# Three-part query and key splits by PSUM corrections, and three moves in the first stage

**Profiler page.** One profiled execution on the slowest core, in us unless ns is written; L12 is line 12 of the kernel. 1 busy time (PEld: TensorE's weight loads), 2 busy tenths in 40 slices (PEclk: granted clock), 3 DMA queues, 4 the chain that ended last, 5 costly groups with the idle time before them and its releaser, 6 DMA issues.

```text
span 1002.2 us, 15270 instructions; the slowest of 8 cores (991.8 to 1002.2 us)
## 1 busy us (share of the span) xinstructions
PE 837.0 (84%) x4936; PEld 418.7 (42%) x4936; DVE 665.3 (66%) x1872; ACT 488.5 (49%) x842; POOL 271.6 (27%) x389
## 2 busy tenths in 40 slices
PE   2899899899987889995778778789999889898577
PEld 1552222222242347654544444354646326333335
DVE  5998999899275862164879999954223787774341
ACT  1535566566832542163548888852112454257122
POOL 4511912600021430041126446733001122010130
PEclk9987999999996999996995676769999799799558
DMA  8457103000026400058132520000001521730210
GB/s 236 158 140 210 27 17 90 17 1 1 1 75 173 103 23 1 1 149 208 35 88 79 185 61 2 2 1 1 1 0 41 139 60 43 187 110 2 52 27 11
DMA packets 42228, 69.07 MB, mean 69 GB/s; under 512 B 10398, under 2 KB 30630, under 8 KB 41382
## 3 DMA queue, kind: packets, MB, share of 16 engines
q1 hardware_dynamic: 41326, 67.90, 24.9%
q10 hardware_dynamic: 824, 0.20, 0.1%
HBM read 51.54 MB, written 14.61 MB: 66 GB/s over the span
## 4 chain that ended last, share of the span: by engine, by line
PE 49%; DVE 23%; issue 11%; DMA 7%; ACT 4%; SPq 4%; POOL 2%; ACTq 0%; DVEq 0%; POOLq 0%
PE ps L760 9%; PE ps L736 7%; PE ps L1357 6%; PE ps L1427 5%; PE ps L1388 4%; DVE work L1934 4%; PE ps L1465 3%; PE ps L772 2%; DMA work<-work 2%; DVE work L1896 2%; DVE work L2016 2%; DVE work L1937 2%; PE ps L1436 2%; SPq L1124 2%; PE ps L1391 1%
## 5 line engine op out<-in xcount | busy, mean ns | idle before, releaser
L1775 ACT ACTIVATE work<-ps 128x1024 f32<-128x1024 f32 (+1 forms) x232 | 221.2, 982 | 165.5 <-PE ps L1388 57.5
L1934 DVE TENSOR_REDUCE work<-ps 128x1 f32<-128x512 f32 x320 | 204.4, 684 | 31.0 <-PE ps L1357 30.4
L660 POOL TENSOR_TENSOR work<-work,minus_half 128x2 f32<-128x2 f32 (+1 forms) x36 | 26.1, 725 | 379.2 <-DVE work L885 379.2
L1357 PE MATMUL ps<-work 96*128 96x512 bf16 x320 | 114.1, 416 | 7.7 <-DVE work L1934 5.7
L760 PE MATMUL ps<-work,weights 128*128 128x512 f32 (+1 forms) x224 | 92.6, 575 | 2.7 <-ACT work L801 2.7
L1937 DVE TENSOR_REDUCE work<-ps 128x2 f32<-128x308 f32 x144 | 59.5, 468 | 38.8 <-PE ps L1362 38.7
L911 DVE TENSOR_TENSOR x<-x,ps 128x512 f32<-128x512 f32 (+1 forms) x34 | 21.5, 633 | 95.0 <-PE ps L736 95.0
L772 PE MATMUL ps<-work,weights 128*128 128x512 f32 (+1 forms) x144 | 64.8, 601 | 10.7 <-ACT work L801 8.4
L1427 PE MATMUL ps<-work,v_ones 128*32 128x512 f32 x512 | 69.1, 611 | 3.9 <-DVE work L1896 3.5
L1388 PE MATMUL ps<-work 98*128 98x512 bf16 x256 | 70.0, 390 | 2.6 <-ACT work L1775 2.3
L1357 PEld LDWEIGHTS ps<-work 96*128 96x128 bf16 x320 | 27.9, 100 | 96.6 <-DVE work L1934 75.9
(11 more groups left out here) (147 smaller groups left out, 1460.4 us busy)
## 6 DMA issues: line engine op xcount, KB each, us to landing
q_parts<-work SPq DMA_DIRECT2D x20, 384.0 KB, 2.8
work<-q_parts SPq DMA_DIRECT2D x37, 192.0 KB, 3.6
work<-q_parts SPq DMA_DIRECT2D x37, 128.0 KB, 3.4
k_parts<-work SPq DMA_DIRECT2D x12, 384.0 KB, 2.9
work<-k_parts SPq DMA_DIRECT2D x24, 192.0 KB, 3.6
work<-k_parts SPq DMA_DIRECT2D x24, 128.0 KB, 3.5
work<-q_parts SPq DMA_DIRECT2D x37, 64.0 KB, 3.3
weights<-in_L_xcond_w_ada SPq DMA_DIRECT2D x1, 2304.0 KB, 13.0
```

Of the source, the lines that this page charges most:

```text
L1357: last = nc.tensor.matmul(dst, qs[0:R_PAIRS, j, t * P:(t + 1) * P], k_cols(a, u, R_PAIRS, j, kh * CW, CW), start=True, stop=True)
L1775: nc.scalar.activation(dst, src, ACT.Exp, scale=SCALE).then_inc(exp_done, 1)
L1934: ins_ = nc.vector.tensor_reduce(rows_max[:, j, t, kh:kh + 1], src, AX.X, ALU.max)
```

**Timings so far.**

| what | value |
|---|---|
| measured time, median of 3 (lowest, highest) | 1019.77 us (1009.75 to 1080.89) |
| profiled execution: time, span of the slowest core | 1004.42 us, 1002.2 us |
| spans of the eight cores | 991.8 to 1002.2 us |
| granted TensorE clock, cores | 0.866 to 0.877 |
| busy TensorE / VectorE / ScalarE / GpSimd | 837.0 / 665.3 / 488.5 / 271.6 us |
| chain that ended last, by engine | TensorE 49%, VectorE 23%, issue 11%, DMA 7%, ScalarE 4%, SyncE's queue 4%, GpSimd 2% |

**Task.**

```
L0: x += gate*proj(self_attention(ln(x)*(1+scale)+shift))      # all 1024 keys
    x += proj(cross_attention(ln(x), context, mask)); x += gate*mlp_gelu(modulated ln(x))
L1: x += gate*proj(window_attention(...))                      # windows of 128
    x += gate*proj(topk_cross_attention(...))                  # 16 best of 154 keys
    x += gate*swiglu(...)
L2: x += proj(cross_attention(ada_ln(x), ada_ln(context)))
L3: self attention, cross attention with ln(context), mlp (gelu, tanh)
modulations: silu(cond) @ w_ada + b_ada
q = h @ w_q + b_q ; k = h @ w_k + b_k ; scores = q.k / 4 ; softmax ; @ v
```

**Patch.**

- Split: ScalarE writes the first bf16 part from PSUM; TensorE adds minus that part to the same PSUM bank (a product with minus the identity); VectorE writes the second part from the bank; TensorE takes that off too; ScalarE writes the third. The fp32 copies, the differences and GpSimd's part are gone, and no split is put off. The context's keys are split in the same way.
- The second and third early modulations and the mask go from VectorE to GpSimd.
- The context's transposes move into the first token stage, ahead of the second chunk's values, and its key and value products stand beside score tiles 8 to 31 instead of 0 to 15, each after its tile. SyncE loads unit 1 ahead of storing the context's keys.

```diff
-EARLY_ADA = [(0, 0, 4), (0, 4, 12), (3, 0, 4)]
+EARLY_ADA = [(0, 0, 4), (3, 0, 4), (0, 4, 12)]
 ...
+        def part_stands(it, m, part):
+            lin, sn = it["lin"] + m, it["split"] + m
+            return [(hi_ready, sn + 1), (mid_ready, sn + 1), (lin_free[lin % 4], lin // 4 + 1)][part]
 # sp_token
-                        sp.wait_ge(lo_ready, n + 1)
+                        sp.wait_ge(*part_stands(it, m, 2))
 ...
             if ATTENTION[s][0] == "self":
+                loads.units(1, 2)
                 if s == 0:
                     store_context_keys(sp)
-                loads.other_units()
+                sp.wait_ge(rows_loaded, 16 * (base(s, "maxrow") + 1))
+                loads.units(2, UNITS)
 # pool_token
-                if it["kind"] in ("q", "qkv") and it is not late_split(s):
-                    for m in range(len(it["tiles"])):
-                        pool_split(pool, it, m)
 # pe_token
+            def take_off(it, m, part):
+                lin, sn, w = it["lin"] + m, it["split"] + m, it["tiles"][m][2]
+                pe.wait_ge(mid_ready if part else hi_ready, sn + 1)
+                nc.tensor.matmul(ps[:, lin % 4, 0:w], minus_ident[:, :], split[sn % SPLITS][:, part, 0:w], start=False, stop=True, skip_group_check=True)\
+                    .then_inc(less_mid if part else less_hi, 1)
 ...
                         last.then_inc(lin_full, 1)
+                        if m >= 1:
+                            take_off(it, m - 1, 0)
+                        if m >= 2:
+                            take_off(it, m - 2, 1)
+                    T = len(it["tiles"])
+                    if kind == "q":
+                        take_off(it, T - 1, 0)
+                        if T >= 2:
+                            take_off(it, T - 2, 1)
+                        take_off(it, T - 1, 1)
                     if kind == "qkv":
                         early_spread(n_item)
+                        if context and t0:
+                            context()
 ...
-                        last.then_inc(pair_full, 1)
+                            if t == nt - 1:
+                                last.then_inc(pair_full, 1)
+                            if t == 0:
+                                take_off(it, T - 1, 0)
+                            if t == 1:
+                                take_off(it, T - 2, 1)
+                            if t == 3:
+                                take_off(it, T - 1, 1)
 # act_token
-                        if sn >= 2:
-                            act.wait_ge(mid_ready, sn - 1)
-                        nc.scalar.activation(x32[sn % 2][:, 0:w], ps[:, n % 4, 0:w], ACT.Identity, bias=bias).then_inc(hi_ready, 1)
-                        nc.scalar.activation(split[sn % SPLITS][:, 0, 0:w], ps[:, n % 4, 0:w], ACT.Identity, bias=bias)\
-                            .then_inc(lin_free[n % 4], 1)
+                    def upper(m):
+                        ...
+                        nc.scalar.activation(split[sn % SPLITS][:, 0, 0:w], ps[:, n % 4, 0:w], ACT.Identity,
+                                             bias=split_bias(bname, what, tile)).then_inc(hi_ready, 1)
+                    def lower(m):
+                        ...
+                        act.wait_ge(less_mid, sn + 1)
+                        nc.scalar.activation(split[sn % SPLITS][:, 2, 0:w], ps[:, n % 4, 0:w], ACT.Identity,
+                                             bias=split_bias(bname, what, tile)).then_inc(lin_free[n % 4], 1)
+                    for m in range(T):
+                        upper(m)
+                        if m >= 2:
+                            lower(m - 2)
                     if kind == "qkv":
                         early_spread(n_item)
+                    for m in range(max(0, T - 2), T):
+                        lower(m)
 # dve_split
-                dve.wait_ge(lin_free[n % 4], n // 4 + 1)
-                if sn >= 2:
-                    dve.wait_ge(lo_ready, sn - 1)
-                link(nc.vector.tensor_tensor(xrest[sn % 2][:, 0:w], x32[sn % 2][:, 0:w], split[sn % SPLITS][:, 0, 0:w], ALU.subtract))
-                nc.vector.tensor_copy(split[sn % SPLITS][:, 1, 0:w], xrest[sn % 2][:, 0:w]).then_inc(mid_ready, 1)
+                dve.wait_ge(less_hi, sn + 1)
+                nc.vector.tensor_scalar(split[sn % SPLITS][:, 1, 0:w], ps[:, n % 4, 0:w], split_bias(it["spec"][2], what, tile), None, ALU.add)\
+                    .then_inc(mid_ready, 1)
 ...
-                if late_split(s):
-                    dve_split(dve, late_split(s), link)
 # pe_attention
             for k in range(M):
+                max_tile(0, k)
                 if beside:
                     beside(k)
-                max_tile(0, k)
 # the first attention's beside
+            def context_beside(tile):
+                at = tile - 8
+                ...
+                if at < 0 or at % 3 == 2:
+                    return
+                l, piece = divmod(at - at // 3, 4)
+                ...
+                if piece == 0:
+                    kc_product(l, 0)
+                if piece == 1:
+                    kc_product(l, 1)
+                    kc_take_off(l, 0, 0)
+                if piece == 2:
+                    vc_product(l, 0)
+                    kc_take_off(l, 1, 0)
+                    kc_take_off(l, 0, 1)
+                if piece == 3:
+                    vc_product(l, 1)
+                    kc_take_off(l, 1, 1)
 # gpsimd
+            pool_mask(pool)
 # vector: beside_first_stage
-                if n_items == CONTEXT_AFTER + 2:
-                    early_modulations(1)
-                    early_modulations(2)
```

More of the change, by code:

```diff
@@ L525, in bias_col_head_last, with split_bias @@
             return bias_cols_hl[:, c:c + 1]
+        def split_bias(name, what, tile):
+            return bias_col_head_last(name, tile + (KT if what == "k" else 0))
         def split_uses(s):
@@ L590, in sp_token @@
                 return
-            if ATTENTION[s][0] != "self" and not late_split(s):
+            if ATTENTION[s][0] != "self" and not second_queries(s):
                 wait_stored(sp, first_stored)
@@ L631, in half_tiles, with second_queries @@
             return slice(n * half, n * half + n)
-        def late_split(s):
+        def second_queries(s):
             last = [it for it in order.stages[s] if it["kind"] != "gates"][-1]
             return last if last["kind"] == "q" and last["t0"] else None
[L638 to L651, removed]
         def pool_token(pool, s):
@@ L684, in spread_early, with pe_token @@
             return 0 < n_item < len(items) and items[n_item]["kind"] == "spread" and items[n_item - 1]["kind"] == "qkv"
-        def pe_token(pe, s, attention_tail):
+        def pe_token(pe, s, attention_tail, context=None):
             pe.wait_ge(w_loaded[s % 2], 16 * weight_count[s])
@@ L844, in act_token @@
                     bname = it["spec"][2]
-                    for m, (what, tile, w) in enumerate(it["tiles"]):
+                    T = len(it["tiles"])
+                    def upper(m):
+                        what, tile, w = it["tiles"][m]
                         n, sn = it["lin"] + m, it["split"] + m
-                        bias = bias_col_head_last(bname, tile + (KT if what == "k" else 0))
                         act.wait_ge(lin_full, n + 1)
-                        if sn >= 2:
-                            act.wait_ge(mid_ready, sn - 1)
                         if sn >= SPLITS:
                             act.wait_ge(parts_stored[sn % SPLITS], 16 * (sn // SPLITS))
-                        nc.scalar.activation(x32[sn % 2][:, 0:w], ps[:, n % 4, 0:w], ACT.Identity, bias=bias).then_inc(hi_ready, 1)
-                        nc.scalar.activation(split[sn % SPLITS][:, 0, 0:w], ps[:, n % 4, 0:w], ACT.Identity, bias=bias)\
-                            .then_inc(lin_free[n % 4], 1)
+                        nc.scalar.activation(split[sn % SPLITS][:, 0, 0:w], ps[:, n % 4, 0:w], ACT.Identity,
+                                             bias=split_bias(bname, what, tile)).then_inc(hi_ready, 1)
+                    def lower(m):
+                        what, tile, w = it["tiles"][m]
+                        n, sn = it["lin"] + m, it["split"] + m
+                        act.wait_ge(less_mid, sn + 1)
[5 more added lines that the diff above has]
+                            lower(m - 2)
                     if kind == "qkv":
                         early_spread(n_item)
+                    for m in range(max(0, T - 2), T):
+                        lower(m)
+                    if kind == "qkv":
                         act.wait_ge(pair_full, it["v"])
@@ L860, in act_token, with dve_split @@
                                              pair_view(nt).rearrange("p t (h e) -> p t h e", e=HD), ACT.Copy).then_inc(pair_free, 1)
+                        if context and t0:
+                            context()
```

(150 more changed lines are left out.)

63 lines of the change are left out of this document (14 added, 49 removed).

**Predicted.** Pace was set by score tiles sharing a stretch with context pieces, and by the query stages' split chain. Stage terms summed to minus 3 us; placed a little lower still for the profiled 1004.42 against median 1019.77: 1014 us, range 999 to 1028.

**Outcome.** Run time went up by 1.4%.

Over 20 runs of each kernel the median went from 1012.74 to 1024.78 us (1001.19 to 1080.89 before, 1016.07 to 1037.14 after). The two medians are 12.0 us apart; the ratio, which is taken from fast runs alone, is 1.0144, 95% interval 1.0111 to 1.0177: some 14.6 us of 1012.74.

The account below looks back on a forecast made before the run.

Parts of the forecast that it names:

- the saving of about 3 us of a tile's latency: Every tile's split: removing one ScalarE read, one VectorE pass and the GpSimd pass takes about 3 us off its latency.
- Each query chunk costs about 2.5 us of standing still: TensorE waits for ScalarE, VectorE and ScalarE again after a query chunk: about 2.5 us, twice per wide query stage.
- The stage was put at plus 4: Top-k stage, whose split was already hidden before the change: plus 4 us.
- The window stage gains 4 us, as stores start the loads: Window stage, where stores start the loads: minus 4 us.
- The two cross stages gain 2 us each: Cross stages one and two: plus 5 us for stalls, minus 7 for an earlier store and no late split, minus 2 each.
- The first stage costs 3 us: First stage: maxima about 3 us later, context's corrections add about 3, reductions now hidden give back about 3: plus 3.
- The narrow self stage gains 2 us: Narrow self stage: minus 2 us in the sum.
- The strongest way to the other side: TensorE's new waits fall through in every stage: 27 us, so 1045 us; slower by over 2% had chance 0.05.

**Why the prediction was wrong.**

The forecast was 1014 us for a kernel whose runs then had a median of 1019.77 us, slightly faster. Measured: 1024.78 against 1012.74 us over 20 runs each, a ratio of 1.0144 with an interval of 1.0111 to 1.0177, so slower. That 1024.78 lies within the forecast's range of 999 to 1028 says nothing for its mechanism. What failed are two steps: the saving of about 3 us of a tile's latency, on which the gains of the cross, window and narrow self stages were built, and SyncE's new wait, which had no term in the sum.

**The main cause** is that the split by corrections puts work on TensorE, the engine that sets the pace of a token stage, and makes it stand at the end of each chunk of queries. With the old split put back alone (and with it two early modulations back on VectorE) the kernel took 1.0023 of before, 0.9978 to 1.0068, so about 12 of the 14.6 us are the split's; the intervals leave 6 to 18, and the two modulations were not tried apart from it. In the top-k stage the way from a chunk's products to what follows grew by 2.1 and 2.4 us. With the same corrections, but the second chunk's transposes put ahead of the wait, 1.87 us of the first stand was gone, the three wide query fronts were 1.4 to 2.3 us shorter, and the kernel took 1.0087 of before (1.0053 to 1.0122).

**The second cause** is one line of SyncE's list. The loads of units 2 and 3 wait for unit 0's row in both self attentions, not in the first alone. In the narrow one this put the weights' loads beside the row transfer that TensorE waits for (on one core 5.0 us became 7.1 and the wait 2.2 became 4.2; on the slowest 7.7 and 4.8), and the clock granted in the 8 us afterwards was 0.59 and 0.50, against 0.79 before. That attention took 55.1 instead of 49.8 us; with the wait left out there alone it took 50.2, and the kernel 1.0102 of before (1.0048 to 1.0156). With this wait left out and the transposes put ahead, both in one kernel, the time was 1.0082 (1.0054 to 1.0110), so that the two gains add up in time was not shown.

Point by point:

- *Each query chunk costs about 2.5 us of standing still.* Right in size: 2.13 us behind the first chunk of the top-k stage and 2.41 behind the second. The stage was put at plus 4 and took 4.5 more on its front and gave 0.3 back.
- *A tile's latency falls by about 3 us.* Wrong in size, and behind the misses on the window and narrow self stages. From ScalarE's first copy to the last part a chunk's first tile took 3.75 us before and 3.85 after, its second 4.27 and 3.10; counted from the chunk's first product the gain is 1.1 us, and in the window and narrow self stages a chunk's last part stood 0.8 to 2.0 us later than before. The passes that go were summed as a saving (0.68, 0.69 and 1.15 are 2.5 us and not 3), but ScalarE writes the third part in GpSimd's place (0.69 us; two ScalarE passes per tile in both kernels), and the two corrections bring two handovers to TensorE, the first of them behind the next tile's products.
- *The window stage gains 4 us, as stores start the loads.* The front grew by 4.6 and the attention gave 2.8 back: plus 1.8. TensorE makes 16 corrections of 0.22 us there, 3.5 us together, in a stretch where it has no idle time, and the old chain on three other engines had gone on beside it.
- *The two cross stages gain 2 us each from the earlier store and the split that is no longer put off.* The first ended 1.1 us shorter (plus 3.7, minus 4.8; with the old split put back its attention was 2.2 us shorter than before too, so not all of it is the split's). The chain read before the change went from the late split's last pass at 308.76 us (its second tile's; the first tile's began at 306.86) over its store and loads to a transfer of 6.39 us; that transfer carries a row of maxima and not the split's parts. The second ended 2.6 us longer: plus 3.4 and only 0.8 given back, so its late split seems to have been nearly hidden.
- *The first stage costs 3 us.* The front took 0.7 more. Its terms were wrong in opposite ways: with the old split put back, and the two modulations with it, the front was 3.0 us shorter than before; the new split and those modulations took 3.7.
- *The narrow self stage gains 2 us.* It lost 7.6: 2.3 on its front and 5.3 in the attention, of which SyncE's wait is 4.9. The wait stands in the diff and had no term in the sum; this stage was the largest single miss.
- *The strongest way to the other side* was named rightly, TensorE's waits in every stage, but priced at 27 us, with 5% for slower by over 2%. The waits came as named, and the split cost about 12 us, under half of that.
- The median of three runs, 1019.77 us, was read as high against the profiled 1004.42 us and the forecast lowered for it. The 20 runs' median of 1012.74 says the reading was right, and it is no part of what the change does; with it, 1014 us would have been no change.

VectorE's cast in the old split took 0.43 us alone, and 1.26 us when it began at 44.53 us during a GpSimd remainder that ended at 45.51 us; of the 240 full-tile casts of the eight cores, all that began with GpSimd at work took 1.26 to 1.27 us and all others 0.43. The page *SBUF — State Buffer* of the Trainium skill, section "SBUF: two separate sides", says that the two engines share a pair of ports as an exclusive lock, which a GpSimd instruction needs, and so does a VectorE one in a two-port mode or with two inputs from SBUF: the one that starts first has the pair for its whole length and the other is blocked. The trace agrees. In the new split GpSimd has no part, and VectorE's pass took 0.73 to 0.75 us on every full tile. VectorE's saving in work is real; that it shortened the path no run shows.

**What to carry to other kernels.**

Count a pass moved to another engine by what that engine's list then waits for, not by what the old engines save: VectorE and GpSimd had 69 us less work and the kernel took 14.6 us more, about 12 of them for the split, since TensorE set the pace and now stood in its list for the others. Where a correction must come back from another engine, put other ready work ahead of it: the next chunk's transposes there were worth 1.4 to 2.3 us per wide query stage for no extra work. And when a load order is changed for one stage, look at every stage that shares the line.

**What the runs showed of the hardware.**

- A correction product of 128x512 in bf16 adds 0.22 us to TensorE's list at the full granted clock (its record has 0.38 us, overlapped with the next): 16 of them took 3.45 us in the window stage. At the end of a chunk of queries four corrections and the waits for ScalarE and VectorE between them came to 2.4 us.
- A row transfer issued by ScalarE's queue took 5.0, 5.2, 6.0 and 7.7 us on one core each of four runs, with the weights of SyncE's queue issued from 5.5, 6.6, 1.6 and 0.7 us ahead of it. The order is not strict: on another core of the changed kernel it took 5.1 us with the weights issued 0.1 us ahead. The page *DMA: Bandwidth & Descriptors* of the Trainium skill, section "Issuing engines are not separate DMA queues", says that transfers of all issuing engines run on the same 16 DMA engines and interleave; the runs agree with it.
- One wait of 4.8 us of TensorE was followed by 8 us at a granted clock of 0.50, one of 2.4 us by 0.79; the clock was 1.00 ahead of both. Whether the length of the wait alone decides this, no run here tells.
